# Graph attention over 8 cores: the wide matmul form for heads 1 to 3 as well as head 0

### Which function is being tuned?

```python
h = (x @ W.T + b).reshape(N, H, DH).transpose(1, 0, 2)
a = jnp.einsum('hnd,hdk->hnk', h, aw)
scores = leaky_relu(a[:, :, 0][:, :, None] + a[:, :, 1][:, None, :], ALPHA)
p = softmax(where(adj > 0, scores, NEG), axis=2)
out = einsum('hij,hjd->hid', p, h).transpose(1, 0, 2).reshape(N, H * DH)
return layernorm(x + out)
```

### What does the change do?

A head of number `SUMMED_FROM` or higher uses the narrow form: three matmuls of 65 columns per place, `hi` by the leading values, `hi` by the rests and `lo` by the leading values, all into the same 65 columns. A lower head uses the wide form: one matmul of `hi` by both halves (130 columns) and one of `lo` by the leading values into the second half; the two halves of the accumulator then stay apart, the copy to SBUF takes 780 elements per partition and not 390, and GpSimd adds the halves. The boundary moves from 1 to 4.

```diff
-SUMMED_FROM = 1
+SUMMED_FROM = 4
```

### What did one profiled run look like?

One profiled execution on the slowest core, in us unless ns is written; L12 is line 12 of the kernel. 1 busy time (PEld: TensorE's weight loads), 2 busy tenths in 40 slices (PEclk: granted clock), 3 DMA queues, 4 the chain that ended last, 5 costly groups with the idle time before them and its releaser, 6 DMA issues.

```text
span 387.5 us, 17010 instructions; the slowest of 8 cores (384.8 to 387.5 us)
## 1 busy us (share of the span) xinstructions
PE 364.3 (94%) x7671; PEld 286.4 (74%) x7671; DVE 350.2 (90%) x477; ACT 330.3 (85%) x459; POOL 317.6 (82%) x259
## 2 busy tenths in 40 slices
PE   8999999989999999997999999999999999999890
PEld 2455555435665556557999999999989999899890
DVE  0879998989978974999899999999999999999995
ACT  1676664298899899879899999999999999999992
POOL 1198795068789876998799999999999999999981
PEclk9999999999999999999999999999999999999996
DMA  7989899779997762035001001001010010000004
GB/s 199 312 215 258 236 257 283 204 208 296 229 305 219 200 208 96 27 83 151 5 3 44 5 6 44 4 15 34 4 31 18 3 39 11 3 3 5 3 3 163
DMA packets 19240, 42.96 MB, mean 111 GB/s; under 512 B 2224, under 2 KB 2272, under 8 KB 19168
## 3 DMA queue, kind: packets, MB, share of 16 engines
q1 hardware_dynamic: 19168, 41.88, 38.1%
HBM read 39.23 MB, written 2.65 MB: 108 GB/s over the span
## 4 chain that ended last, share of the span: by engine, by line
PE 34%; POOL 28%; ACT 17%; DVE 11%; issue 3%; DMA 2%; SPq 2%; DVEq 0%; ACTq 0%; POOLq 0%
POOL word L969 24%; PE acc L440 21%; ACT word L567 8%; ACT word L573 7%; PE acc L493 6%; PE acc L506 3%; DMA x_in<-x_t_dram 2%; DVE word L765 2%; DVE x_max L708 2%; PE acc L508 2%; POOL res L1005 1%; DVE place L713 1%; DVE y L743 1%; POOL sums L999 1%; PE s_ps L422 1%
## 5 line engine op out<-in xcount | busy, mean ns | idle before, releaser
L765 DVE SCALAR_TENSOR_TENSOR word<-s_ps,r_word,mask 128x768 f32<-128x768 f32 x256 | 239.8, 1016 | 0.6 <-PE acc L493 0.6
L969 POOL TENSOR_TENSOR word<-word,mask 128x768 f32<-128x768 f32 x128 | 197.1, 1571 | 16.0 <-ACT word L573 14.8
L493 PE MATMUL acc<-place,word 128*128 128x65 f16 x6048 | 188.3, 193 | 7.3 <-POOL word L969 5.2
L493 PEld LDWEIGHTS acc<-place,word 128*128 128x128 bf16 (+1 forms) x6048 | 186.6, 98 | 8.9 <-POOL word L969 6.5
L440 PE MATMUL acc<-w_parts,place 128*128 128x512 f16 x576 | 131.9, 379 | 1.4 <-DVE y L743 1.2
L567 ACT ACTIVATE word<-s_sb,neg_r_word 128x768 f32<-128x768 f32 x128 | 119.3, 937 | 2.5 <-PE acc L493 1.9
L573 ACT ACTIVATE word<-word,r_word 128x768 f32<-128x768 f32 x128 | 119.3, 938 | 0.5
L440 PEld LDWEIGHTS acc<-w_parts,place 128*128 128x128 f16 x576 | 52.9, 97 | 59.9 <-issue 1.7
L979 POOL TENSOR_TENSOR place<-y,place 128x512 f16<-128x512 f32 x48 | 57.2, 1212 | 21.6 <-ACT place L601 21.5
L974 POOL TENSOR_TENSOR place<-x_in,place 128x512 f16<-128x512 f32 x33 | 40.7, 1261 | 21.4 <-ACT place L589 21.4
L601 ACT ACTIVATE place<-y 128x512 f16<-128x512 f32 x48 | 29.5, 626 | 10.4 <-DVE y L743 10.2
(11 more groups left out here) (101 smaller groups left out, 165.1 us busy)
## 6 DMA issues: line engine op xcount, KB each, us to landing
raw<-adj_t_dram SPq DMA_DIRECT2D x48, 384.0 KB, 5.8
x_in<-x_t_dram SPq DMA_DIRECT2D x48, 256.0 KB, 5.3
s_sb<-s_rows_dram SPq DMA_DIRECT2D x7, 384.0 KB, 3.8
res<-x_dram SPq DMA_DIRECT2D x6, 256.0 KB, 3.5
out_dram<-res SPq DMA_DIRECT2D x6, 256.0 KB, 2.7
place<-w_n_dram SPq DMA_DIRECT2D x4, 256.0 KB, 5.2
place<-w_t_dram SPq DMA_DIRECT2D x4, 256.0 KB, 7.0
x_biased_dram<-res SPq DMA_DIRECT2D x4, 256.0 KB, 3.5
```

The lines of the kernel that those rows point to most:

```text
L493: last = nc.tensor.matmul(out, part[:, first:first + P], own, start=m == 0 and place == 0 and turn == 0, stop=turn == 2, skip_group_check= ...
L765: nc.vector.scalar_tensor_tensor(out=word[:, slot_of(n), :], in0=s_ps[h % 2][:, 0:ROWS], scalar=r_word[:, k, h:h + 1], in1=mask[:, k, :], ...
L969: nc.gpsimd.tensor_tensor(tile, tile, mask[:, tile_at(h, m), :], ALU.mult).then_inc(pool_words, 1)
```

### How long did it take before?

| | |
|---|---|
| time, median of 3 runs | 388.97 us (388.93 to 391.44) |
| the profiled execution, its own time | 389.36 us |
| its span, slowest core | 387.5 us (cores 384.8 to 387.5) |
| TensorE matmuls busy | 364.3 us (94%), 7671 matmuls |
| VectorE busy | 350.2 us (90%) |
| ScalarE busy | 330.3 us (85%) |
| GpSimd busy | 317.6 us (82%) |
| matmul of 130 columns, line 506 (head 0) | mean 220 ns, 288 of them |
| matmul of 65 columns, line 508 (head 0) | mean 192 ns, 288 of them |
| matmul of 65 columns, line 493 (heads 1 to 7) | mean 193 ns, 6048 of them |

### Faster or slower?

Change in run time: +0.36%.

The kernel became slightly slower: 389.95 us (median of 22 runs) against 388.66 us (22 runs of the kernel before beside them), a ratio of 1.0036 with a 95% interval of 1.0019 to 1.0053. That is 0.7 to 2.1 us, most likely 1.4 us. Runs in which some cores had a granted clock of 0.92 or less and the time was over 405 us (one of the 22, at 412.49 us) are left out of every ratio. The profiled execution has a span of 387.0 us on its slowest core. The median span of its eight cores is 386.6 us; in the profiled execution of the kernel before it is 385.8 us.

What follows compares the result with a forecast made beforehand. Every engine was taken as nearly full, GpSimd tightest: 2.9 us more there, less about 0.4 us at head 1's start and about 1 us into idle time, gave 1.5 us more, 390.5 us, range 388.4 to 392.2 us.

Steps and rivals of the forecast that it cites:

- 2.9 us of added sums: Heads 1 to 3 on GpSimd: one 0.888 us sum of the halves per head plus 0.1 us of issue, 2.9 us more.
- 0.4 us off at the start of head 1: Start of head 1: it waits for slots that TensorE frees, so faster matmuls take off about 0.4 us.
- 1 us taken up by idle time: GpSimd, 190 to 370 us: about 1 us of the additions goes into its 1.9 us of idle time while ScalarE leads.
- GpSimd and not TensorE paces heads 1 to 3: From head 0's end: GpSimd is tightest and leads most of the chain; TensorE holds it only from 255.18 to 266.43 us.
- The net price of the sums: GpSimd, heads 1 to 3: 2.9 us of additions less about 1 us that goes into its idle time.
- ScalarE's copies grow by 0.9 us: ScalarE's copy of the sums, three wide heads: from 0.488 to 0.801 us each, 0.9 us in all.
- The saving per pair: TensorE, 288 pairs per head: about 58 ns replaces 62.5 ns, saving 4 ns each, 3.7 us for three heads.
- The rival: Heads 1 to 3: TensorE paces, GpSimd's additions hide in waits, 3.7 us come off, giving 385.3 us; no separate chance stated.

### Why was the prediction right, and where it was not?

The prediction was 390.5 us, a change of +1.5 us, as the sum of three terms on GpSimd: 2.9 us of added sums, 0.4 us off at the start of head 1, 1 us taken up by idle time. The measured time was 389.95 us against 388.66 us, a ratio of 1.0036 (1.0019 to 1.0053), most likely +1.4 us. The total held, and so did the argument that GpSimd and not TensorE paces heads 1 to 3. That the total came within 0.1 us is partly luck: two terms were about 0.7 us too small, in opposite directions.

**The main cause is GpSimd's three added sums.** With the sums alone, on otherwise unchanged narrow matmuls, the kernel took 1.0067 of the time before (1.0042 to 1.0093), 2.6 us more; the span of the median core (the median of the eight cores' spans, over all executions) rose by 2.55 us. With the wide matmuls and copies as well, which is the change, the median core rose by 1.45 us. So the wide form gives back about 1.1 us when the sums are there. Without the sums it gave nothing (0.9994, 0.9972 to 1.0015; the median core -0.05 us), so the two parts do not simply add up: there ScalarE with its wide copies stood in the chain of waits instead of GpSimd. That ScalarE is what took the gain back is read from the chain and was not isolated by a run.

**The net price of the sums was put at 1.9 us (2.9 less 1 for idle time); it was 2.55 us.** Three sums of 0.885 us with 0.1 us of issue each are 2.95 us of work. In the profiled executions 2.28 us of it reached GpSimd's denominators (0.73 to 0.78 us for each sum), and GpSimd got another 0.57 us back in heads 5 to 7, where its denominators come every 28.31 us after and every 28.50 us before. That is 1.2 us that went into idle time, close to the 1 us predicted. What the sum left out is that the end is then not GpSimd's alone.

**What was missed is VectorE's part.** It asks for head 4's denominators after tile 22, four tiles earlier than in head 3. Delayed by three sums they come 2.2 us late for it, on all cores, and from there VectorE's words set the end of the kernel after. Its rhythm is 28.74 us per head in every kernel here, GpSimd's 28.3 us, so VectorE never makes the delay good. Yet this wait is the path, not the cause: with the inversion after tile 26 in heads 4 to 7 it vanished, and the kernel still took 1.0018 (0.9995 to 1.0042), its median core 1.2 us over the kernel before instead of 1.45, with GpSimd's last words and TensorE at the end of the chain.

**The step that failed is the gain at the start of head 1, put at "about 0.4 us" for slots that TensorE frees.** GpSimd makes its first denominators at 190.00 us before and at 188.74 us after (medians of the cores), 1.26 us earlier, and over all runs the wide form gives back about 1.1 us beside the sums. The mechanism was another one too. Where no gap disturbs it, GpSimd needs 10.75 to 10.85 us from the release of head 0's last tiles to these denominators with either form, so the faster matmuls give it 0 to 0.1 us. What was not foreseen is that TensorE's unexplained gap of 0.5 to 1.6 us, on seven of eight cores before, is absent after the change on all eight. In the chain of waits of the kernel before it stood as plain issue time of TensorE from 182.78 to 184.38 us. Another 0.36 us of the 1.26 lies ahead of head 1 and is a difference between two executions.

**The chain of waits was read only to 290 us, and only as GpSimd's and TensorE's.** From 266 to 327 us it runs over ScalarE in the kernel before. The 1 us for idle time "while ScalarE leads" allows for this, but that ScalarE's copies grow by 0.9 us stood in no term. In the kernel after, where GpSimd and VectorE lead behind head 1, that cost nothing that can be seen.

**The saving per pair was near: 4 ns predicted, 5.0 ns measured.** From start to start, a narrow tile of 18 matmuls takes 550 ns and a wide one of 12 takes 520 ns (medians of all tiles of heads 1 to 7 on all cores of the two kernels, outside the stretches at the lower clock), which is 91.7 ns for the three narrow matmuls of a place and 86.7 ns for the pair. Over three heads that is 4.3 us of TensorE and not 3.7 us. The single costs were both about 1 to 2 ns too high: the 31.25 ns came from a chain row that counts 360 matmuls, where 366 start in that stretch (30.7 ns each), and in a stream the 130 column matmul costs 56 ns, less than the 58 ns worked out from the latencies of 220 and 193 ns.

The Trainium skill, in TensorE: Matmul & The Clock Gate, under "Back-to-back issue gap", gives N/2.4 + 2.5 ns for an isolated warm matmul; the estimate from it is 86.2 ns for the pair and 88.8 ns for three of 65 columns. The trace agrees on the pair within 0.5 ns and has the three 3 ns dearer; the measurement decides.

**That size did not matter**, and this part of the argument was right: from 195 to 255 us TensorE's idle time before its matmuls went from 0.4 to 5.7 us on the profiled cores, 5.5 us of it waiting for GpSimd's words. The rival, in which TensorE paces heads 1 to 3 and 3.7 us come off, is excluded by the run without the sums (0.9994, and 0.9972 at the lowest); there the wide matmuls of heads 2 and 3 brought GpSimd forward by 0.04 and 0.05 us. With only head 1 in the wide form, GpSimd was 1.45 us early in head 1 and 0.66 us early after one sum, with nothing more gained behind it.

### What carries over to other kernels?

When several engines are all full, moving work off one is worth only what that engine holds up, stretch by stretch: read the wait that ends last in each stretch, and expect the relief elsewhere to turn into idle time. Work added to the fullest engine costs most of its duration each time (here 0.73 to 0.84 us of 0.98), so a form that trades a faster matmul for an addition on another engine pays only where the matmuls hold something up. When a step is delayed, look for the engine that asks for its result earliest in the fixed order, because a delay that reaches a second full engine can stay there. And when the time of the slowest core cannot tell two theories apart, compare the median core over all executions: here its intervals are 0.4 to 0.7 us wide, those of the ratios 1.3 to 2.3 us.

### What was not expected of the hardware?

TensorE's granted clock fell in the wide stretch, which it never did in that stretch before. Core 0 of the kernel after, TensorE alone (stretch, length, busy and matmuls, granted clock, DMA share, GB/s):

```profile
226.00:228.00 2.00, 2.00 (x29) 0.51 0.00 0
228.00:230.00 2.00, 2.00 (x34) 0.64 0.31 112
230.00:232.00 2.00, 2.00 (x51) 1.00 0.30 85
```

That is the 1.2 GHz level for about 3 us, with 29 matmuls in 2 us and then 51 at 2.4 GHz. Before it fell, TensorE had been busy for 27.25 of 30 us. Six of the eight cores have this once between 225 and 259 us; in the kernel before, in the one with narrow matmuls and sums and in the one with only head 1 wide no core has it. It cost GpSimd nothing: from its denominators in head 2 to those in head 3 it needs 29.08 to 29.13 us on the four cores whose clock fell at 225 us, and 29.11 and 29.13 us on the two whose clock never fell.

In the run without the sums two cores had more of it. TensorE has another gap, of 2.33 and 1.95 us, in a stretch of narrow matmuls at 291 to 294 us, and the granted clock falls to 0.50 at 294 us, right behind it. The gap on core 0:

```profile
293.63 4.89 PE L493 MATMUL acc<-place,word 128*128 128x65 f16 x105 [2.33 <-issue]
```

On these two cores GpSimd's denominators in head 6 come 29.56 and 29.76 us after those in head 5, on the other six 28.50 to 28.55 us. Which part of that 1.1 us or so is the gap and which the clock stays open.

Also open is what TensorE's gap after 97 matmuls of head 1 is. It stands at the same place in both kernels whose head 1 is narrow, on seven cores of one and four of the other, which fits a late block of instructions and is not shown to be one.
